# The store of the last graph's first tile, issued from ScalarE's queue

## The chip, the cores and the metric

The kernel runs on the 8 cores of one Trainium2 chip. Each core works on 4 of the 32 graphs and nothing passes between cores. The time is device microseconds of the slowest core. In this document ACT is ScalarE, DVE is VectorE, PE is TensorE, POOL is GpSimd and SP is SyncE, which computes nothing and issues DMAs.

## The reference

Two graph layers run one after the other, on `x` of 32 graphs x 256 nodes x 256 features, with a 0/1 adjacency per graph. Each reads a layer-normalised, rectified `x` and adds its result to `x`.

```python
h = jnp.maximum(_layernorm(x, axis=-1), 0.0)
x = x + _L0_gnn_ref(h, L0_gnn_W, L0_gnn_a, adj)      # graph attention, softmax over a masked 256x256 matrix
h = jnp.maximum(_layernorm(x, axis=-1), 0.0)
x = x + _L1_gnn_ref(h, adj, Wq, Wk, Wv, Wg, bg)      # 8-head attention, then a sigmoid gate
# the gate at the end of L1:
gate = jax.nn.sigmoid(jnp.concatenate([c, x], axis=2) @ Wg.T + bg)
return gate * x + (1.0 - gate) * c
```

## The kernel before

A core holds its four graphs in SBUF. A graph has 256 nodes, which are two tiles of 128 partitions (T = 2); a tile of output is 128 rows of 256 floats, 128 KB. Every engine runs a list of steps written out by hand, graph by graph and interleaved between graphs, and the lists meet only through semaphores. SP's list comes at the end of the kernel: loads of `x`, `adj`, its transpose and the weights; `spread_mask(g)`, which copies the mask between partitions in 12 small DMAs per graph; then the stores; then a wait for all stores.

The end of the program is what matters here. For the last graph (g = 3) the gate is worked out tile by tile: PE finishes the gate's product (line 344), ACT applies the sigmoid into `G` (line 704), DVE multiplies `D` by `G` (line 558) and adds `XC` into `OUT` (line 565), each once per tile, so `mix_product(3, 0); mix_product(3, 1); output(3, 0); output(3, 1)`. Each `output(3, t)` adds one to the semaphore `fin[3]`. On SP, `store(3, 0)` waits for `fin[3]` at 1 and issues the DMA of the first tile (line 839), and `store(3, 1)` waits for `fin[3]` at 2 and issues that of the second. The whole graph 2 is stored just before them by one DMA of 256 KB. Each DMA adds 16 to `out_done[g % 2]` when it has landed; SP's last steps (line 847) wait for `out_done[0]` at 32 and `out_done[1]` at 48 (graph 1 and the two tiles of graph 3), and then all engines meet at the end of the block (line 39).

ACT's list ends with `table(); gate_sigmoid(3, 0); gate_sigmoid(3, 1)`. Before the change every DMA of the kernel is issued by SP.

Of the kernel before, what the change touches and what calls it, by code (L numbers as in the profile page):

```python
# [13 lines left out]
def gnn_kernel(nc: bass.Bass, x, adj, adjt, w0, a0, wq, wk, wv, wg, bg, out):  # L14
# [19 lines left out]
    x_v, adj_v, adjt_v, out_v = rows(x), rows(adj), rows(adjt), rows(out)  # L34
# [4 lines left out]
    with ctx:  # L39
# [3 lines left out]
        def sbs(name, n, shape, dt):  # L43
            return [sb(f"{name}_{k}", shape, dt) for k in range(n)]
# [4 lines left out]
        def sems(name, n):  # L49
            return [sem(f"{name}_{k}") for k in range(n)]  # L50
# [33 lines left out]
        XC, OUT = sbs("XC", 2, [P, T, F], f32), sbs("OUT", 2, [P, T, F], f32)  # L84
# [34 lines left out]
        gd_made, fin = sems("gd_made", GRAPHS), sems("fin", GRAPHS)  # L119
        out_done = sems("out_done", 2)  # L120
# [4 lines left out]
        tiles = lambda t: slice(0, T) if t is None else slice(t, t + 1)  # L125
        upto = lambda g, t: T * g + (T if t is None else t + 1)
# [463 lines left out]
        def _(act):  # L590
# [15 lines left out]
            def inverse_std(k, g):  # L606
                act.wait_ge(ln_mv[k], g + 1)
                act.activation(lnv[:, k, g, :], mv[:, k, g, :, 1], ACT.Ln, bias=eps[:, 0:1]).then_inc(ln_log[k], 1)
                act.wait_ge(ln_log[k], g + 1)
                act.activation(rstd[:, k, g, :], lnv[:, k, g, :], ACT.Exp, scale=-0.5).then_inc(ln_rstd[k], 1)  # L610

            def features_out(g):
                act.wait_ge(h_t, g + 1)
                if g >= 2:
                    act.wait_ge(wh_mm, T * (g - 1))
                act.activation(flat(HT[g % 2][:, :, :]), ring["h", g][:, :], ACT.Copy).then_inc(h_out[g], 1)

            def product_out(t, g):
                act.wait_ge(wh_mm, T * g + t + 1)
                if t == 0:  # L620
                    act.wait_ge(ln_rstd[0], g + 1)
                    if g >= 2:
                        act.wait_ge(hp_mm, g - 1)
                act.activation(WH[g % 2][:, t, :], ring["wh", t, g][:, 0:F + 2], ACT.Copy, scale=rstd[:, 0, g, t:t + 1]).then_inc(wh_out, 1)

            def gat_leaky(g):
                act.wait_ge(sib_t, g + 1)
                if g >= 2:
                    act.wait_ge(hp_mm, g - 1)
                for t in range(T):  # L630
                    act.activation(E0[g % 2][:, t, :], ring["sib", g][:, 0:N], ACT.Prelu, bias=WH[g % 2][:, t, F + 1:F + 2],
                                   alpha=SLOPE).then_inc(e0_leaky, 1)

            def column_exps(g):
                act.wait_ge(e0_max, g + 1)
                for t in range(T):
                    last = act.activation(E0[g % 2][:, t, :], E0[g % 2][:, t, :], ACT.Exp, bias=nm0[:, g, t:t + 1], scale=-1.0,
                                          accum_out=rs0[:, g, t:t + 1])
                last.then_inc(e0_exp, 1)
# [23 lines left out]
            def value_out(g):  # L663
                act.wait_ge(v_mm, g + 1)
                act.activation(flat(V[g][:, :, :]), ring["v", g][:, :], ACT.Copy).then_inc(v_out, 1)
# [13 lines left out]
            def inverse_sum(o, g):  # L679
                own = LAST_FIRST and (o, g) == (FT - 1, GRAPHS - 1)  # L680
                if own:
                    act.wait_ge(sum_mm, 1)
                else:
                    act.wait_ge(pv_mm, FT * g + o + 1)
                if g:
                    act.wait_ge(c_out, FT * (g - 1) + o + 1)
                act.activation(RI[:, o, :], ring["sum" if own else "pv", o, g][:, N:2 * N], ACT.Ln).then_inc(r_log, 1)  # L687
                act.wait_ge(r_log, FT * g + o + 1)
                act.activation(RI[:, o, :], RI[:, o, :], ACT.Exp, scale=-1.0).then_inc(r_inv, 1)

            def gate_exp(g, t=None):
                act.wait_ge(z_mm, upto(g, t))
                if g >= 2:
                    act.wait_ge(gd_made[g - 2], T)
                act.activation(G[g % 2][:, :, :] if t is None else G[g % 2][:, t, :], two(ring["z", g, 0][:, :]) if t is None else ring["z", g, t][:, 0:F], ACT.Exp, scale=-1.0).then_inc(z_exp, step(t))

            def table():
                act.preload_act_table_set("sigmoid_and_others")

            def gate_sigmoid(g, t):  # L700
                act.wait_ge(z_mm, upto(g, t))
                if g >= 2:
                    act.wait_ge(gd_made[g - 2], T)
                act.activation(G[g % 2][:, t, :], ring["z", g, t][:, 0:F], ACT.Sigmoid).then_inc(s_made, 1)

            def gate_inverse(g, t=None):

                v = G[g % 2][:, tiles(t), :]
                act.wait_ge(g_cut, upto(g, t))
                act.activation(v, v, ACT.Ln, bias=1.0).then_inc(g_log, step(t))  # L710
                act.wait_ge(g_log, upto(g, t))
                act.activation(v, v, ACT.Exp, scale=-1.0).then_inc(g_made, step(t))

            features_out(0); features_out(1); inverse_std(0, 0); inverse_std(0, 1); product_out(0, 0)
            product_out(1, 0); inverse_std(0, 2); gat_leaky(0); product_out(0, 1); product_out(1, 1); column_exps(0)
            gat_leaky(1); weights(0); column_exps(1); sum_leaky(0); product_out(0, 2); product_out(1, 2)
# [9 lines left out]
            exps(7, 2); gate_exp(1); gate_inverse(0); exps(0, 3); exps(1, 3); inverse_sum(0, 2); exps(2, 3)  # L726
            exps(3, 3); gate_inverse(1); exps(4, 3); inverse_sum(1, 2); exps(5, 3); exps(6, 3); exps(7, 3)
            value_out(3); gate_exp(2); inverse_sum(0, 3); inverse_sum(1, 3); gate_inverse(2); table(); gate_sigmoid(3, 0)
            gate_sigmoid(3, 1)

        @block.gpsimd
        def _(pool):
# [71 lines left out]
        @block.sync  # L804
        def _(sp):
            def load_graph(g, *what):
                for name in what:
                    dst, src, signal = {"x": (X, x_v, x_in), "adjt": (ADJT, adjt_v, adjt_in), "adj": (ADJ, adj_v, adj_in)}[name]
                    sp.dma_start(dst[g][:, :, :], src[g]).then_inc(signal[g], 16)

            def load_w0():
                sp.dma_start(w0s[:, :, 0:F], cols(w0)).then_inc(w0_in, 16)

            def load_a0():
                sp.dma_start(a0r[:, :], a0.rearrange("n u -> u n")).then_inc(a0_in, 16)

            def load_weights(n):
                if n < 3:
                    sp.dma_start(raw[n][:, :, :], cols((wq, wk, wv)[n])).then_inc(w_in[n], 16)
                else:  # L820
                    to, half = ((raw[3], slice(FT, 2 * FT)), (wgc, slice(0, FT)))[n - 3]
                    sp.dma_start(to[:, :, :], cols(wg)[:, half, :]).then_inc(w_in[n], 16)

            def spread_mask(g):

                sp.wait_ge(m1_made[g], 1)
                if g >= 2:
                    sp.wait_ge(st_mm, FT * (g - 1))
                for c in range(HG):
                    for r in range(HG):  # L830
                        if r != c:
                            sp.dma_start(MR[g % 2][r * DK:(r + 1) * DK, c, :, :], M1[g][c * DK:(c + 1) * DK, :, :]).then_inc(mr_in[g], 16)

            def load_bias():
                sp.dma_start(bgs[:, :], bg).then_inc(bg_in, 16)

            def store(g, t=None):
                sp.wait_ge(fin[g], upto(0, t))
                sp.dma_start(out_v[g][:, tiles(t), :], OUT[g % 2][:, tiles(t), :]).then_inc(out_done[g % 2], 16)

            load_graph(0, "x"); load_graph(1, "x"); load_a0(); load_w0(); load_graph(2, "x"); load_graph(0, "adjt")
            load_graph(1, "adjt"); load_weights(0); load_graph(3, "x"); load_weights(1); load_graph(1, "adj")
            load_weights(3); load_graph(3, "adj"); load_weights(2); load_graph(2, "adjt"); load_graph(3, "adjt")
            load_weights(4); load_bias(); load_graph(0, "adj"); load_graph(2, "adj"); spread_mask(0); spread_mask(1)
            spread_mask(2); spread_mask(3); store(0); store(1); store(2); store(3, 0); store(3, 1)
            for k, stores in enumerate((2, 1 + T)):
                sp.wait_ge(out_done[k], 16 * stores)

# [34 lines left out]
```

## Time and profile before

| | us |
|---|---|
| median of 3 runs | 105.87 (105.51 to 106.5) |
| the profiled execution | 105.64 |
| its span, slowest core (core 5) | 103.8 |
| spans of the eight cores | 102.9 to 103.8 |
| time outside the span (105.64 - 103.8) | 1.8 |

| engine, core 5 | busy us | share of the span |
|---|---|---|
| PE matmul | 94.2 | 91% |
| DVE | 76.6 | 74% |
| ACT | 62.4 | 60% |
| POOL | 27.3 | 26% |

The span runs from the first to the last instruction of a core. Busy shares are means over the whole span. A row of the trace gives the start of an instruction in us from the span's start and how long it took; for a DMA that an engine issues this is the issue alone, and the landing of its data is given apart. A row with x2 or more merges instructions that follow each other, and its length runs from the first one's start to the last one's end.

### The profile page before, as it was taken

To read this page: it belongs to the slowest core of one execution; us is meant where nothing else is said; L and a number is where in the kernel's file an instruction comes from. 1 tells how busy PE (TensorE), PEld (TensorE's weight loads), DVE (VectorE), ACT (ScalarE), POOL (GpSimd) and SP (SyncE) were. 2 spreads that over 40 slices of the span, in tenths; PEclk is the share of its full clock that TensorE was granted. 3 is DMA by queue.
4 is the path that set the end of the run, shared out by engine and by line. 5 is a ranking of instruction groups with operands and counts; after the bars stand their busy time and mean duration, and the time that the engine had idled before them with its cause. 6 is when DMAs were issued, how large, how long until landed. Compare 5 with 4: busy or idle time off the path is not lost.

```text
span 103.8 us, 2745 instructions; the slowest of 8 cores (102.9 to 103.8 us)
## 1 busy us (share of the span) xinstructions
PE 94.2 (91%) x992; PEld 70.6 (68%) x992; DVE 76.6 (74%) x288; ACT 62.4 (60%) x143; POOL 27.3 (26%) x38
## 2 busy tenths in 40 slices
PE   1999989699999999999999999999999999999900
PEld 0339847477997996777957896965597559968600
DVE  1389489999999959789909599999406816788840
ACT  4024899779696643878368751034678499649600
POOL 5000009400001974383000099000000063660400
PEclk9999999999999999999999999999999999999985
DMA  2999899500002211111110000121000000033041
GB/s 32 277 250 258 176 310 346 173 2 0 6 11 55 57 39 51 54 48 43 54 51 13 6 0 13 51 56 39 6 0 0 6 0 0 0 110 101 3 166 39
DMA packets 8464, 7.53 MB, mean 73 GB/s; under 512 B 1281, under 2 KB 8449, under 8 KB 8450
## 3 DMA queue, kind: packets, MB, share of 16 engines
q1 hardware_dynamic: 8450, 7.35, 25.4%
q8 instruction: 8, 0.13, 0.6%
q14 instruction: 6, 0.05, 0.3%
HBM read 4.72 MB, written 1.05 MB: 56 GB/s over the span
## 4 chain that ended last, share of the span: by engine, by line
PE 81%; DVE 7%; DMA 3%; ACT 2%; issue 2%; DVEq 0%
PE bank L147 8%; PE bank L254 8%; PE bank L297 7%; PE bank L149 7%; PE bank L148 7%; PE bank L285 7%; PE bank L344 6%; PE bank L210 5%; PE bank L185 4%; DMA X<-in_x 3%; PE bank L280 3%; PE bank L310 3%; PE bank L277 3%; DVE XN L466 2%; PE bank L219 2%; PE bank L354 2%
## 5 line engine op out<-in xcount | busy, mean ns | idle before, releaser
L500 DVE CUSTOM_DVE_ANT_0 SM<-bank,MN 128x256 f32<-128x256 f32 x64 | 22.9, 417 | 1.4 <-PE bank L254 1.4
L677 ACT ACTIVATE PT<-bank 128x512 f32<-128x512 f32 x32 | 17.0, 601 | 4.5 <-PE bank L285 3.2
L784 POOL TENSOR_TENSOR PA<-PT 128x256 f32<-128x256 f32 x12 | 9.1, 772 | 37.4 <-ACT PT L677 37.3
L518 DVE TENSOR_TENSOR PA<-PT 128x256 f32<-128x256 f32 x20 | 8.8, 472 | 4.9 <-ACT PT L677 4.9
L254 PE MATMUL bank<-KT,QT 32*128 32x256 f32 x128 | 8.8, 393 | 0.2 <-issue 0.2
L185 PE MATMUL bank<-w0s,HT 128*128 128x258 f32 (+1 forms) x32 | 8.4, 389 | 0.4 <-DVE HT L444 0.4
L297 PE MATMUL bank<-PT,V 128*32 128x256 f32 x128 | 8.5, 384 | 0.0
L285 PE MATMUL bank<-QT,KT 32*128 32x256 f32 x128 | 8.3, 373 | 0.0
L452 DVE BATCH_NORM_STATS2 bst<-X 128x6 f32<-128x256 f32 x16 | 6.0, 416 | 2.9 <-DMA X<-in_x 1.5
L210 PE MATMUL bank<-WH,E 128*128 128x256 f32 x32 | 7.7, 384 | 0.1
L344 PE MATMUL bank<-wgc,C 128*128 128x256 f32 x32 | 7.6, 379 | 0.0
L157 PE MATMUL bank<-identb 128*128 128x512 bf16 x15 | 5.6, 487 | 2.1 <-POOL identb L740 2.1
L767 POOL TENSOR_SCALAR MN<-ADJ 128x512 bf16<-128x512 int32 x2 | 3.9, 1928 | 13.7 <-DMA ADJ<-in_adj 13.6
L254 PEld LDWEIGHTS bank<-KT,QT 32*128 32x128 f32 x128 | 6.0, 184 | 1.6 <-ACT QT L661 0.5
L185 PEld LDWEIGHTS bank<-w0s,HT 128*128 128x128 f32 x32 | 5.6, 190 | 1.9 <-issue 0.8
L210 PEld LDWEIGHTS bank<-WH,E 128*128 128x128 f32 x32 | 5.7, 189 | 1.6 <-issue 0.9
L285 PEld LDWEIGHTS bank<-QT,KT 32*128 32x128 f32 x128 | 6.3, 184 | 0.6
L344 PEld LDWEIGHTS bank<-wgc,C 128*128 128x128 f32 x32 | 5.8, 190 | 0.6
L297 PEld LDWEIGHTS bank<-PT,V 128*32 128x32 f32 x128 | 3.5, 109 | 3.4 <-issue 1.7
L775 POOL TENSOR_TENSOR WH<-WH,ri 128x512 f32<-128x512 f32 x2 | 2.1, 1040 | 13.9 <-DVE ri L483 13.9
L671 ACT ACTIVATE NMT<-bank 128x256 fp32r<-128x256 f32 x4 | 1.5, 382 | 6.7 <-PE bank L262 6.7
L687 ACT ACTIVATE RI<-bank 128x256 f32<-128x256 f32 x8 | 3.1, 382 | 4.1 <-PE bank L310 4.1
(125 smaller groups left out, 247.8 us busy)
## 6 DMA issues: line engine op xcount, KB each, us to landing
MR<-M SPq DMA_DIRECT2D x48, 32.0 KB, 1.9
X<-in_x SPq DMA_DIRECT2D x4, 256.0 KB, 4.4
ADJT<-in_adjt SPq DMA_DIRECT2D x4, 256.0 KB, 7.3
ADJ<-in_adj SPq DMA_DIRECT2D x4, 256.0 KB, 7.8
out_dram<-OUT SPq DMA_DIRECT2D x3, 256.0 KB, 2.5
w0s<-in_w SPq DMA_DIRECT2D x1, 256.0 KB, 4.5
raw<-in_wq SPq DMA_DIRECT2D x1, 256.0 KB, 7.8
raw<-in_wk SPq DMA_DIRECT2D x1, 256.0 KB, 9.7
```

The lines of the kernel that those rows point to most:

```text
L147: pe.matmul(ps, lh, rh, start=start and n == 0, stop=False)
L148: pe.matmul(ps, lh, rl, start=False, stop=False)
L185: last = pe.matmul(ps[:, 0:n], HT[g % 2][:, f, t * P:(t + 1) * P], w0s[:, f, 0:n], start=(f == 0), stop=(f == FT - 1))
L210: last = pe.matmul(ps[:, t * F:(t + 1) * F], E0[g % 2][:, j, t * P:(t + 1) * P], WH[g % 2][:, j, 0:F], start=(j == 0), stop=(j == T - 1))
L254: last = pe.matmul(ps[r][:, t * N:(t + 1) * N], QT[g % 2][d, o, t * P:(t + 1) * P], KT[g % 2][d, o, :], start=True, stop=True)
L285: last = pe.matmul(ps[r][:, t * N:(t + 1) * N], KT[g % 2][d, o, t * P:(t + 1) * P], QT[g % 2][d, o, :], start=False, stop=(t == T - 1))
L297: last = pe.matmul(ps[r * DK:(r + 1) * DK, 0:N], V[g][:, t, o * P + r * DK:o * P + (r + 1) * DK], PT[HG * o + r][:, t, :], start=(t == 0), ...
L344: last = pe.matmul(ring["zt", g, t], C[g % 2][:, half, t * P:(t + 1) * P], wgc[:, half, :], start=False, stop=(half == FT - 1 and (t + 1) ...
L500: last = dve.tensor_tensor_reduce(out=SM[u][:, t, :], in0=ring["s", u, g][:, t * N:(t + 1) * N], in1=MN[g][:, t, :], scale=-1.0, scalar=BI ...
L518: dve.tensor_tensor(PA[u][:, :], PT[u][:, 0, :], PT[u][:, 1, :], ALU.add).then_inc(p_add[FT * g + u // HG], 1)
L677: act.activation(flat(PT[u][:, :, :]), ring["st", u, g][:, :], ACT.Exp, scale=SCALE).then_inc(p_exp, 1)
L784: pool.tensor_tensor(PA[u][:, :], PT[u][:, 0, :], PT[u][:, 1, :], ALU.add).then_inc(p_add[FT * g + u // HG], 1)
```

## The change

The DMA of the last graph's first tile, `store(3, 0)`, is taken out of SP's list and put at the end of ACT's, with the same wait and the same semaphore to signal. SP keeps `store(3, 1)` and its final waits.

```diff
@@ ACT
+            def store(g, t):
+                act.wait_ge(fin[g], upto(0, t))
+                act.dma_start(out_v[g][:, tiles(t), :], OUT[g % 2][:, tiles(t), :]).then_inc(out_done[g % 2], 16)
+
-            gate_sigmoid(3, 1)
+            gate_sigmoid(3, 1); store(3, 0)
@@ SP
-            spread_mask(2); spread_mask(3); store(0); store(1); store(2); store(3, 0); store(3, 1)
+            spread_mask(2); spread_mask(3); store(0); store(1); store(2); store(3, 1)
```

The end of SP's program before, with the semaphores that each instruction waits for:

```order
L839 DMA out_dram<-OUT 128x2x256 [waits fin_0]
L839 DMA out_dram<-OUT 128x2x256 [waits fin_1]
L839 DMA out_dram<-OUT 128x2x256 [waits fin_2]
L839 DMA out_dram<-OUT 128x256 [waits fin_3] x2
L39 UNCONDITIONAL_BRANCH [waits out_done_1,out_done_0]
```

The same place of SP's program after the change (the lines are 4 further down in the file):

```order
L843 DMA out_dram<-OUT 128x2x256 [waits fin_0]
L843 DMA out_dram<-OUT 128x2x256 [waits fin_1]
L843 DMA out_dram<-OUT 128x2x256 [waits fin_2]
L843 DMA out_dram<-OUT 128x256 [waits fin_3]
L39 UNCONDITIONAL_BRANCH [waits out_done_1,out_done_0]
```

One of the two DMAs of 128x256 has left; nothing else of SP's program has moved. The end of ACT's program after the change, from the last graph-2 gate steps on:

```order
L710 ACTIVATE G<-G 128x512 [waits g_cut]
L712 ACTIVATE G<-G 128x512 [waits g_log]
L698 ACT_TABLE_LOAD
L704 ACTIVATE G<-bank 128x256 [waits gd_made_1,z_mm] x2
L716 DMA out_dram<-OUT 128x256 [waits fin_3]
L39 UNCONDITIONAL_BRANCH
```

The DMA of line 716 is new and is the last thing before the branch to the end of the block; the rows above it stand as before. The programs of PE, DVE and POOL are unchanged.

## Rows read from the trace of the kernel before

**Rows 1.** The cores: span and granted TensorE clock of each.

```profile
core 5: 103.8 us, clock 0.984
core 6: 103.6 us, clock 1.000
core 7: 103.4 us, clock 0.986
```

**Rows 2.** The chain that ended last, core 5, its last four rows.

```profile
97.75 0.39 ACT G L704
98.24 0.39 DVE D L558
99.02 0.42 DVE OUT L565
99.43 0.33 DVEq L39
```

**Rows 3.** Timeline of core 5: DVE's two last outputs, then ACT's last work.

```profile
99.02 0.75 DVE L565 TENSOR_TENSOR OUT<-D,XC 128x256 f32<-128x256 f32 x2
...
97.75 0.82 ACT L704 ACTIVATE G<-bank 128x256 f32<-128x256 f32 x2 [0.74 <-PE bank L344]
```

**Rows 4.** Timeline of core 5, SP: the last three issues, each in its own stretch.

```profile
97.96 0.37 SPq L839 DMA_DIRECT2D out_dram<-OUT  x1
...
99.46 0.34 SPq L839 DMA_DIRECT2D out_dram<-OUT  x1
...
100.24 0.34 SPq L839 DMA_DIRECT2D out_dram<-OUT  x1
```

**Rows 5.** SP's waits on core 5, 97 to 104 us: total, times, longest.

```profile
SPq L847 <- DMA out_dram<-OUT: 2.7, 1, 2.7
SPq L839 <- DVE OUT L565: 1.4, 1, 1.4
```

**Rows 6.** Timeline of SP, 99 to 103 us, cores 6 and 7: both last stores.

```profile
100.29 1.12 SPq L839 DMA_DIRECT2D out_dram<-OUT  x2
...
98.75 1.12 SPq L839 DMA_DIRECT2D out_dram<-OUT  x2
```

**Rows 7.** Timeline of core 5, SP, elsewhere: mask copies, and first two loads.

```profile
37.27 8.02 SPq L832 DMA_DIRECT2D MR<-M  x13
...
0.73 0.96 SPq L809 DMA_DIRECT2D X<-in_x  x2
```

**Rows 8.** DMA view of core 5, 101.0 to 102.4 us: queues, packets, share of 16 engines.

```profile
DMA packets 137, 0.13 MB, mean 94 GB/s; under 512 B 15, under 2 KB 136, under 8 KB 136
...
q14 instruction: 1, 0.01, 6.0%
```

**Rows 9.** DMA view of core 5, 102.3 to 103.0 us.

```profile
DMA packets 9, 0.01 MB, mean 12 GB/s; under 512 B 1, under 2 KB 9, under 8 KB 9
```

**Rows 10.** DMA view: instruction packet of core 6 (101.7-102.4 us), core 7 (100.2-102.0 us).

```profile
q14 instruction: 1, 0.01, 5.1%
...
q14 instruction: 1, 0.01, 5.9%
```

**Rows 11.** DMAs of core 5: landing after issue, for stores, bias, first load.

```profile
DMA to landing us min/median/max: 1.7/2.2/3.1
...
bgs<-in_bg SPq DMA_DIRECT2D x1, 1.0 KB, 7.1
...
X<-in_x SPq DMA_DIRECT2D x1, 256.0 KB, 3.5
```

**Rows 12.** All instructions of line 39 on core 5: ACT's and SP's drains.

```profile
L39 ACTq DRAIN  x1: 412/412/412, 98.2 to 98.2; - x1
...
L39 SPq DRAIN  x1: 7/7/7, 103.6 to 103.6; - x1
```

## The prediction

> **What bounds the kernel now.** PE is busy for 91% of the span, but this change touches nothing that PE does, so the page's busy shares are read only to set them aside. The list of cores comes first: they end within 0.9 us of each other, and cores 5 and 6 within 0.2 us [rows 1], so a change at the very end must act on all cores to show in the time of the slowest. The chain that ended last comes second. It runs through ACT's sigmoid, DVE's product and DVE's output, and its last row ends at 99.43 + 0.33 = 99.76 us [rows 2], while the span is 103.8 us [rows 1]. The reader should see that 4 us are missing behind it: no engine computes there. What fills them is the DMA tail, and it is read from SP's own rows.
>
> DVE's first output runs from 99.02 to 99.44 [rows 2], and the pair from 99.02 to 99.77 [rows 3]. SP issues the store of graph 2 at 97.96, that of tile (3, 0) at 99.46, and that of tile (3, 1) at 100.24 [rows 4]. The first of the two small stores therefore leaves 0.02 us behind its data. The second leaves 100.24 - 99.77 = 0.47 us behind its data: it isn't waiting for DVE any more. In the list of waits, SP waits once for DVE's output, not twice (1.4 us), and then 2.7 us for the last landing [rows 5]. The last store is late because SP was still occupied with the one before it. The issue of that one shows 0.34 us, but from its start to the next start are 100.24 - 99.46 = 0.78 us. The other cores show the same distance: the two stores together take 1.12 us on core 6 and on core 7, which is 0.78 + 0.34 [rows 6]. What fills the 0.44 us between the end of one issue and the start of the next isn't shown by a row. Elsewhere issues follow each other more closely: 13 mask copies take 8.02 us, 0.62 us each, and the first two loads take 0.96 us together, 0.48 us each [rows 7]. So 0.78 us is the spacing of these two stores, and I take it to be a property of the pair on one queue.
>
> So the path that ends the program is: DVE's second output at 99.77, SP free at 100.24, landing after 3.1 us (the longest of the three stores) [rows 11] at 103.34, then 103.8 - 103.34 = 0.46 us of waits and the meeting of the engines.
>
> **The change part by part.** It removes one DMA from SP's list, adds one to ACT's, and moves no other instruction.
>
> On SP, the wait for `fin[3]` at 2 is now reached right behind the store of graph 2, whose issue ends at 97.96 + 0.37 = 98.33. Even with 0.78 us for that one, SP stands ready at 98.74, which is 1.03 us ahead of DVE's second output at 99.77. So the last store leaves as the first of the pair does now, 0.02 us behind its data: at 99.79 in place of 100.24. That is 0.45 us earlier. The least it can be is 0, if the distance is not SP's own but that of a part behind both queues; the most that issuing can give is 0.47 us, since the store can't leave ahead of its data.
>
> On ACT, the new DMA stands behind the second sigmoid, which ends at 97.75 + 0.82 = 98.57 [rows 3]. Its wait ends at 99.44, so ACT is ready 0.87 us early and nothing of its own is queued behind it but the end of the block. ACT's drain, which starts at 98.2 now, moves behind the issue; SP's is at 103.6 [rows 12], so about 3.5 us cover it. Without that cover the issue would cost 0.34 to 0.78 us. ACT has issued no DMA in this kernel, so what one costs there is not in the trace. The nearest rows are SP's: 0.34 us for the same shape [rows 4] and 0.62 us for a mask copy [rows 7]. I take 0.34 us since it is the same transfer; either is off the path.
>
> The data of tile (3, 0) must still land before SP's last wait ends. It is issued at 99.46 as before. The end after the change is expected at 103.34 - 0.45 = 102.89, so it has 102.89 - 99.46 = 3.43 us to land. Three stores landed in 1.7 to 3.1 us, and the kernel's first load, of twice the size and on a queue that nothing had used, in 3.5 us [rows 11]. So it is covered in all but the last of these, and that one would cost 0.07 us. The bytes stay the same. Both tiles together were in flight before as well, one 0.78 us behind the other and now 0.33 us behind (DVE's two ends). The queue moved past is SP's alone; POOL issues no DMA.
>
> The third part isn't in the diff. The last store took 3.1 us to land where another took 1.7 us [rows 11]. In the stretch from 101.0 to 102.4 us one packet of the instruction queue takes 6.0% of 16 engines, which is 0.060 x 16 x 1.4 = 1.34 us on one engine [rows 8]. After 102.3 only nine packets are left: eight of data, one under 512 B, the share of a single DMA engine (128 rows / 16 = 8) [rows 9]. One engine loaded instructions for 1.34 us, and its share of the tile waited behind that. On core 6 the packet took 0.051 x 16 x 0.7 = 0.57 us and on core 7 0.059 x 16 x 1.8 = 1.70 us [rows 10]. If this packet keeps its distance to SP's last issue, the whole tail moves 0.45 us and nothing else changes. I count it so, at 0. If it comes at the same time as now, or behind the tile, the tile may get past it: that is a rival below.
>
> The rule of the Trainium skill that speaks against more than this is in "DMA: Bandwidth & Descriptors", section "Issuing engines are not separate DMA queues": DMAs started from several engines run on the same 16 DMA engines, and only the sequencer's time for starting them is saved, usually little beside the transfer. The rows agree on the size, 0.45 us of issue beside 3.1 us to landing; the sum by the rule is the same sum, with no credit for a second queue.
>
> The sum: -0.45 (issue) + 0 (ACT) + 0 (landing) + 0 (instruction packet) = -0.45 us. Against the profiled execution that is 105.64 - 0.45 = 105.19 us. That execution stands 0.23 us under the median of the runs, 105.87, so a median of new runs is expected at 105.87 - 0.45 = 105.42, and I say 105.4 us.
>
> **The rivals.**
>
> No gain, because the distance of 0.78 us is not SP's own. The first store's descriptors may be made in a place that both queues share. Then SP's issue of the second waits until 99.46 + 0.78 = 100.24 although it is another queue, and the time stays at 105.9 us. For it speaks that SP's visible issue ends at 99.80 and the next still starts only at 100.24, so something behind the issue is occupied. Against it: back-to-back copies elsewhere come every 0.48 to 0.62 us. The Trainium skill, "Trace Analysis", section "DMA Instruction — HWDGE (DVE, Sync)", describes such a part: the descriptor generator is shared by the sequencers and locked by one at a time, and the wait for the lock lies inside the profiled issue. By that rule the last store's row would start at 99.79 and be longer than 0.34 us; no run before the change can show it, since one engine alone issued.
>
> More gain, because the instruction packet no longer stands ahead of the tile's last share. From issue to span's end core 6, with the short packet, took 103.6 - (100.29 + 0.78) = 2.5 us, core 5 took 103.8 - 100.24 = 3.56 us and core 7 103.4 - (98.75 + 0.78) = 3.9 us [rows 1, 4, 6]. If every core needed only core 6's time, core 6 itself would be the slowest, as it issues last: 101.07 - 0.45 + 2.5 = 103.1 against 103.8, a gain of 0.7 us; if core 6 too gained its packet's time, up to 0.57 us more, 1.27 us. The times are 105.87 - 0.7 = 105.2 and 104.6 us. For it: one instruction fewer on SP shifts where SP's program is loaded. Against: the packet came between the last issue and the landing on all three cores that I read.
>
> Slower, because a store from ACT lands late. It decides once the landing takes more than 3.43 + 0.45 = 3.88 us from its issue. The slowest small transfer in the trace is the bias load, 1 KB in 7.1 us [rows 11], though behind loads of a whole graph. At that price tile (3, 0) lands at 99.46 + 7.1 = 106.56, and the end is 106.56 + 0.46 = 107.0 in place of 103.8: 105.87 + 3.2 = 109.1 us. Half way, at 5.3 us, it is 107.3 us.
>
> **How the numbers follow.** The forecast, the issue moved and the packet as it is: 55%. No gain: 17%. More gain: 20%, of which a quarter reaches 1.06 us. Slower through ACT's landing: 8%, most of it over 1%. The range is 104.6 to 106.3 us: from the largest gain by the packet to the no-gain case with the spread of the runs above it (105.51 to 106.5). About 1% of this kernel, 1.06 us, is what a measurement can tell from no change. By the cases: faster by over 1% 5%, within 1% 88%, slower by over 1% 7%.
>
> **What would show it.** In the changed kernel's profile SP's last issue should start 0.02 us behind DVE's second output, and ACT's new DMA 0.02 us behind the first. The stretch from SP's last issue to the span's end should be as before on each core, 2.5 to 3.9 us, and the instruction packet should again lie between them. If SP's last issue starts on time but is 0.8 us long, the shared part is right. If the last wait on SP ends more than 3.4 us behind ACT's issue with SP's own tile long landed, ACT's queue is at fault. The prediction is wrong if the stretch from SP's last issue to the end grows by as much as the issue came forward, or if the median moves by over 1%.

## The result, and the profile after

The change is made as described and gains more than forecast.

| | before | after |
|---|---|---|
| median, 20 runs each | 105.78 us | 104.97 us |
| ratio, with its 95% interval | 1 | 0.9918 [0.9900, 0.9936] |
| profiled execution | 105.64 us | 105.59 us |

0.82% of 105.78 is 0.87 us (the two medians are 0.81 us apart), where 0.45 us were forecast. It is still within 1%. The profiled execution of the changed kernel is one of its slower ones, and its slowest core is core 4, which lost its time elsewhere. Its page, the cores, the wait ahead of line 185 and the load of `w0s`:

```profile
span 103.8 us, 2745 instructions; the slowest of 8 cores (101.9 to 103.8 us)
...
q10 hardware_dynamic: 144, 0.13, 0.4%
...
PE 81%; DMA 6%; DVE 5%; ACT 2%; issue 2%; SPq 1%; DVEq 0%
...
L185 PE MATMUL bank<-w0s,HT 128*128 128x258 f32 (+1 forms) x32 | 9.6, 431 | 1.6 <-DMA w0s<-in_w 1.2
...
w0s<-in_w SPq DMA_DIRECT2D x1, 256.0 KB, 6.4
```

The new queue, q10, carries the 144 packets of ACT's store. In the chain DMA has 6% of the span, because the load of `w0s` landed late on this core and PE waited for it at the start; its granted clock from 10 to 14 us was 0.78 there, where it was 1.00 on core 5. That is nothing that the change touches. So the spans can't be compared whole; what can is the end of each core's program. Core 5 after the change, from the list of cores, then the timelines of DVE, ACT and SP:

```profile
core 5: 102.7 us, clock 1.000
...
99.09 0.75 DVE L565 TENSOR_TENSOR OUT<-D,XC 128x256 f32<-128x256 f32 x2
...
97.83 0.81 ACT L704 ACTIVATE G<-bank 128x256 f32<-128x256 f32 x2 [0.74 <-PE bank L344]
99.54 0.38 ACTq L716 DMA_DIRECT2D out_dram<-OUT  x1
...
99.87 0.34 SPq L843 DMA_DIRECT2D out_dram<-OUT  x1
```

DVE's second output ends at 99.09 + 0.75 = 99.84 and SP's last issue starts at 99.87, 0.03 us behind it; before it was 0.47 us [rows 3, 4]. ACT's issue takes 0.38 us. The list of SP's waits on core 5, then the landing of SP's tile and of ACT's, issued at 99.9 and 99.5:

```profile
SPq L851 <- DMA out_dram<-OUT: 2.0, 1, 2.0
...
DMA to landing us min/median/max: 2.3/2.3/2.3
```

The last wait has fallen from 2.7 to 2.0 us [rows 5], though it begins 0.37 us earlier, and SP's last tile lands 2.3 us behind its issue where it took 3.1 us [rows 11]. That second part wasn't forecast. The DMA view of core 5 shows it, first 101.4 to 101.6 us, then 101.7 to 103.0 us:

```profile
q14 instruction: 1, 0.01, 19.4%
...
DMA packets 0, 0.00 MB, mean 0 GB/s; under 512 B 0, under 2 KB 0, under 8 KB 0
```

The instruction packet now starts after 101.4 us, and behind 101.7 us no data packet starts at all, where before the share of one DMA engine was left over behind the packet [rows 9]. It took 0.194 x 16 x 0.2 = 0.62 us here. A long one does no harm there: on core 2 it takes 1.53 us after the change, and the tail is 2.61 us.

All eight cores, each from its timelines, its DMA view and the list of cores, in us (**lag**: DVE's end to SP's last issue; **tail**: from that issue to the span's end; **packet**: its start behind that issue):

| core | 0 | 1 | 2 | 3 | 4 | 5 | 6 | 7 | mean |
|---|---|---|---|---|---|---|---|---|---|
| before, lag | 0.47 | 0.47 | 0.47 | 0.47 | 0.47 | 0.47 | 0.47 | 0.47 | 0.47 |
| before, tail | 2.91 | 2.92 | 2.74 | 3.08 | 2.88 | 3.54 | 2.57 | 3.84 | 3.06 |
| before, packet | 0.68 | 0.79 | 1.00 | 0.89 | 0.64 | 0.80 | 0.67 | 0.75 | 0.78 |
| after, lag | 0.03 | 0.03 | 0.03 | 0.03 | 0.03 | 0.03 | 0.03 | 0.03 | 0.03 |
| after, tail | 2.86 | 2.93 | 2.61 | 2.70 | 2.29 | 2.79 | 2.81 | 2.96 | 2.74 |
| after, packet | 1.47 | 1.53 | 1.44 | 1.65 | 1.81 | 1.60 | 1.44 | 1.75 | 1.59 |

Of 0.76 us between DVE's end and the span's end (0.47 + 3.06 against 0.03 + 2.74), 0.44 us are the issue and 0.32 us the tail. The longest tail has gone from 3.84 to 2.96 us, and the time is that of the slowest core. What core 5 shows is not its own. In the kernel before, exactly nine data packets are left on six of the cores when the instruction packet ends (14 on core 2 and 26 on core 6, where it is shortest), and the first of them starts at that moment. In the changed kernel none is left then on any core.

The table holds a clue. Behind the last issue the packet is once 0.78 and once 1.59 us, but counted from the *other* small store of the kernel before, the one at 0.78 us ahead, it is 0.78 + 0.78 = 1.56 us there. The issue of store (3, 0) in the kernel before and the issue of store (3, 1) in the changed one are the same instruction of SP by count. This gave theory A: the packet belongs to a place in SP's program. The rivals are B, that the gain comes from having two queues, and C, that the packet follows another engine's end.

### The profile page after: what moved, and what is told of

The parts are those of the page before. It is cut to its first block, busy times and chain, and to the rows that moved or that the text cites. A ratio compares the mean times of both kernels' runs of the same rounds, so it can differ in the third digit from the quotient of the medians.

```text
span 103.8 us, 2745 instructions; the slowest of 8 cores (101.9 to 103.8 us)
## 1 busy us (share of the span) xinstructions
PE 95.7 (92%) x992; PEld 71.9 (69%) x992; DVE 75.8 (73%) x288; ACT 62.4 (60%) x143; POOL 27.4 (26%) x38
## 4 chain that ended last, share of the span: by engine, by line
PE 81%; DMA 6%; DVE 5%; ACT 2%; issue 2%; SPq 1%; DVEq 0%
PE bank L147 8%; PE bank L254 8%; PE bank L297 7%; PE bank L149 7%; PE bank L148 7%; PE bank L285 7%; PE bank L344 6%; DMA w0s<-in_w 6%; PE bank L185 6%; PE bank L210 5%; PE bank L280 3%; PE bank L310 3%; PE bank L277 3%; PE bank L354 2%; PE bank L219 2%
## 5 line engine op out<-in xcount | busy, mean ns | idle before, releaser
L185 PE MATMUL bank<-w0s,HT 128*128 128x258 f32 (+1 forms) x32 | 9.6, 431 | 1.6 <-DMA w0s<-in_w 1.2
L185 PEld LDWEIGHTS bank<-w0s,HT 128*128 128x128 f32 x32 | 6.4, 217 | 3.4 <-DMA w0s<-in_w 2.1
L616 ACT ACTIVATE HT<-bank 128x512 f32<-128x512 f32 x2 | 1.2, 598 | 8.9 <-PE bank L165 8.9
L477 DVE CUSTOM_DVE_ANT_0 E<-E,M 128x256 f32<-128x256 f32 x8 | 3.1, 421 | 3.5 <-ACT E L631 3.4
```

The lines of the kernel that those rows point to most:

```text
L185: last = pe.matmul(ps[:, 0:n], HT[g % 2][:, f, t * P:(t + 1) * P], w0s[:, f, 0:n], start=(f == 0), stop=(f == FT - 1))
```

## The experiments

Every experiment was compared with the kernel before on the same chip, in 5 rounds. A table of all of them stands at the end of this section.

**One more instruction on SP, ahead of the stores.** The stores stay as in the kernel before:

```diff
-            spread_mask(2); spread_mask(3); store(0); store(1); store(2); store(3, 0); store(3, 1)
+            spread_mask(2); spread_mask(3); sp.wait_ge(c_made, 7); store(0); store(1); store(2); store(3, 0); store(3, 1)
```

> Edit: the kernel before, with one more instruction in SP's list ahead of the stores (a wait that has long been met); both last stores stay on SP. Theory A (the instruction packet belongs to a place in SP's program: in the kernel before it starts 1.4 to 1.8 us behind the issue of store (3, 0), in the changed kernel as far behind that of store (3, 1), which is the same count of instructions): the packet now starts about 1.5 us behind the issue of the store of graph 2, ahead of both small tiles; SP's last issue stays 0.47 us behind DVE's output, but the stretch from it to the span's end falls from a mean of 3.05 us to about 2.7 us, and the time to 0.996 to 0.997 of the kernel before. Theory B (the shorter tail comes from two queues instead of one): tail 3.05 us, ratio 1.000. Theory C (the packet follows DVE's or ACT's end): packet stays where it is, ratio 1.000.

Measured: 0.9943 [0.9921, 0.9965], tail 2.66 us. Timelines of core 0, DVE and SP, then the DMA view from 99.3 to 99.5 us:

```profile
98.62 0.75 DVE L565 TENSOR_TENSOR OUT<-D,XC 128x256 f32<-128x256 f32 x2
...
99.06 0.82 SPq L839 DMA_DIRECT2D out_dram<-OUT  x2
...
q14 instruction: 1, 0.01, 9.7%
```

The packet starts between 99.3 and 99.5, ahead of the data of both tiles, as A expected and B and C did not. But the ratio is below the 0.996 to 0.997 that A gave, because A had missed something that is in the second row. The two stores on one queue take 0.82 us together, with a second issue of 0.42 us, so on core 0 they start 0.40 us apart, as on every core, where they had started 0.78 us apart. SP's last issue is 0.09 us behind DVE's output (mean of the cores), with no second queue. The distance that I had taken for a property of two stores on one queue was the place in the program too: between one certain instruction of SP and the next there are 0.38 us.

The packet isn't out of the way on every core. On cores 1, 3, 5, 6 and 7 it ends only when data of the first tile is moving. On four of these, all but core 6, SP's second issue is drawn out as well, on core 1 to 1.11 us:

```profile
L839 SPq DMA_DIRECT2D out_dram<-OUT x2: 345/728/1112, 99.8 to 100.2; - x2
```

There the packet starts 0.05 to 0.07 us behind the start of this issue, and the issue ends 0.13 us behind the packet's end. The tails of these four cores are 2.71 to 2.95 us, those of the other four 2.33 to 2.70 us. What ties the issue to the packet isn't shown.

**The same instruction in the changed kernel.** The same edit, in the changed kernel.

> Edit: the changed kernel, with the same one more instruction in SP's list ahead of the stores. Theory A: the packet moves from behind SP's last store to 1.5 us behind the store of graph 2, ahead of both tiles; it was no longer in the way, so the time is as the changed kernel's, 0.992 of before (0.990 to 0.994), with a tail of 2.7 us. Theory B: 0.992 as well. Theory C: 0.992.

Measured: 0.9915 [0.9884, 0.9946], packet 0.1 us behind SP's last issue, tail 2.79 us. All three theories expected this ratio, so it doesn't tell them apart. The tail is no shorter than the changed kernel's 2.74 us; what the packet costs at this place, the kernels with two more instructions below show.

**The instruction behind the stores.** The control for the instruction itself:

```diff
-            ... store(2); store(3, 0); store(3, 1)
+            ... store(2); store(3, 0); store(3, 1); sp.wait_ge(c_made, 7); sp.wait_ge(x_in[0], 16)
```

The two waits make one instruction more: the page counts 2746 in place of 2745.

> Edit: the kernel before, with the one more instruction on SP behind its last store instead of ahead of it (a wait long met, ahead of the final waits). It is the control for the instruction itself. Theory A (place in SP's program): nothing ahead of the stores moves, so SP's last issue is again 0.47 us behind DVE's second output, the instruction packet about 0.8 us behind that issue, and the ratio 0.998 to 1.002. Rival (any additional instruction on SP, or a different length of its program, is what helped): ratio 0.994 as with the instruction ahead.

Measured: 1.0000 [0.9975, 1.0025]. Timeline of core 0, DVE and SP, then the DMA view from 100.8 to 100.9 us:

```profile
98.92 0.75 DVE L565 TENSOR_TENSOR OUT<-D,XC 128x256 f32<-128x256 f32 x2
...
99.37 1.14 SPq L839 DMA_DIRECT2D out_dram<-OUT  x2
...
q14 instruction: 1, 0.01, 85.5%
```

The pair takes 1.14 us again and the packet starts behind 100.8, 0.7 us behind the last issue. With 0.855 x 16 x 0.1 = 1.37 us it is as long as the one on core 5 before. So it is where the instruction stands that counts, not that it is there.

**Two more instructions ahead of the stores**, in the kernel before and in the changed one:

```diff
-            ... spread_mask(0); spread_mask(1)
-            spread_mask(2); spread_mask(3); store(0); ...
+            ... spread_mask(0); sp.wait_ge(c_made, 7); spread_mask(1)
+            spread_mask(2); spread_mask(3); sp.wait_ge(c_made, 7); store(0); ...
```

> Edit: the kernel before, with two more instructions on SP ahead of the stores; both small stores on SP. Theory A: the packet moves by one more DMA, to about 1.9 us behind the store of graph 1 (near 95.4 us), out of the tail altogether; SP's last issue 0.05 to 0.1 us behind DVE's output, as with one instruction; ratio 0.991 to 0.994, a little under the 0.9943 of one instruction since there the packet still lay beside the data of tile (3, 0). If the distance from DVE's end to the last issue comes back to 0.47 us, theory A is wrong.

> Edit: the changed kernel, with the same two more instructions on SP. Against the kernel before with two more it differs by the change alone, with the packet out of the way in both. Theory A: the change is then worth only the 0.06 us between an issue 0.09 us and one 0.03 us behind DVE's output, so ratios within 0.001 of each other, 0.990 to 0.993. Rival (the second queue is worth its 0.45 us by itself): this one 0.004 lower than the other.

Measured: 0.9908 [0.9886, 0.9931] and 0.9904 [0.9883, 0.9926], medians 104.58 and 104.57 us. The lags are 0.09 and 0.03 us, the tails 2.49 us in both. With the packet out of the way in both, the change is worth nothing that can be measured, where B needed a ratio 0.004 lower: theory B is refuted. The timeline of SP on core 0 of the kernel before with two more shows the pair in 0.82 us again:

```profile
99.31 0.82 SPq L839 DMA_DIRECT2D out_dram<-OUT  x2
```

**The two stores exchanged between the queues.** In the changed kernel:

```diff
-            gate_sigmoid(3, 1); store(3, 0)
+            gate_sigmoid(3, 1); store(3, 1)
-            ... store(2); store(3, 1)
+            ... store(2); store(3, 0)
```

> Edit: the two small stores exchanged between the queues: SP issues tile (3, 0) and ACT tile (3, 1). Theory A: the issue of (3, 1) is as early as in the changed kernel, but the packet again starts 1.5 us behind (3, 0), which is 1.2 us behind (3, 1); the last tile's data moves 0.8 to 1.2 us behind its issue, so it mostly gets past and now and then doesn't: ratio 0.992 to 0.996. Theory B (two queues alone matter): 0.992.

Measured: 0.9992 [0.9970, 1.0014]: nothing gained, where I had expected 0.992 to 0.996. Timeline of core 2, then its DMA view from 100.6 to 100.8 and from 102.0 to 103.4 us:

```profile
98.78 0.75 DVE L565 TENSOR_TENSOR OUT<-D,XC 128x256 f32<-128x256 f32 x2
99.23 0.34 SPq L843 DMA_DIRECT2D out_dram<-OUT  x1
99.57 0.37 ACTq L716 DMA_DIRECT2D out_dram<-OUT  x1
...
q14 instruction: 1, 0.01, 41.5%
...
DMA packets 9, 0.01 MB, mean 6 GB/s; under 512 B 1, under 2 KB 9, under 8 KB 9
```

This is the most telling run. The last issue is as early as in the changed kernel, 0.04 us behind DVE's 99.53. But the packet starts after 100.6, about 1.5 us behind store (3, 0) as in the kernel before, and lasts 0.415 x 16 x 0.2 = 1.33 us, to 101.9 at the least. Nine packets start only behind that: the share of one DMA engine again, this time on ACT's queue, q10. The tail is 3.57 us in the mean, and the 0.44 us gained at the issue are lost in it. In this kernel an earlier issue alone is worth nothing while the packet stays where it was.

**The same with one more instruction on SP ahead of the stores.**

> Edit: the kernel with tile (3, 0) on SP and tile (3, 1) on ACT, with one more instruction on SP ahead of the stores. Without it the packet came 1.2 us behind the last issue and the last share landed 1 us behind the others (ratio 0.9992). Theory A: the packet moves ahead of it, to about 1.9 us behind the store of graph 2, the last share lands with the others, and the ratio falls to 0.990 to 0.993. Rival (a last store from ACT is slow by itself): ratio stays at 0.999.

Measured: 0.9942 [0.9922, 0.9962], packet 0.1 us behind the last issue, tail 2.43 us. DMA view of core 2, from 99.4 to 99.6 us, and from 101.3 to 102.4 us:

```profile
q14 instruction: 1, 0.01, 9.7%
...
DMA packets 0, 0.00 MB, mean 0 GB/s; under 512 B 0, under 2 KB 0, under 8 KB 0
```

The left-over share is gone, so a last store from ACT isn't slow by itself. The ratio lies above the expected 0.990 to 0.993, though its interval reaches into it, and this tail is the shortest of all. In its profile DVE ends at 99.88 us in the mean of the cores, against 99.57 us in that of the changed kernel with one more. But one profile each doesn't show a difference of the kernels ahead of the tail: the changed kernel's own profile has 99.96 us. Why the ratio isn't lower stays open.

**One store for both tiles**, from SP:

```diff
-            ... store(2); store(3, 0); store(3, 1)
+            ... store(2); store(3)
-            for k, stores in enumerate((2, 1 + T)):
+            for k, stores in enumerate((2, 2)):
```

> Edit: the kernel before, but both tiles of graph 3 stored by one DMA of 256 KB from SP once both are ready; ACT issues nothing. It takes away the second issue and so tests the 0.45 us without a second queue. SP's last issue should start 0.03 us behind DVE's second output. If the issue distance of 0.78 us on one queue was the cost, the time is under before although twice the bytes move behind the last output: burst 0.6 us longer than for one tile in place of 0.3 us, so a tail of 2.9 to 3.2 us and a ratio of 0.995 to 0.999. If issuing was never on the path, 1.000 to 1.005.

Measured: 0.9965 [0.9940, 0.9989]. The issue is 0.03 us behind DVE's output, the packet 1.88 us behind it, the tail 3.11 us. All as expected: twice the bytes behind the last output cost 0.4 us against the changed kernel's tail of 2.74.

**Both small stores from ACT:**

```diff
-            gate_sigmoid(3, 1); store(3, 0)
+            gate_sigmoid(3, 1); store(3, 0); store(3, 1)
-            ... store(2); store(3, 1)
+            ... store(2)
```

> Edit: both small stores issued by ACT, none by SP; SP's program is one instruction shorter than in the changed kernel. It moves the instruction packet the other way: later instead of earlier. Theory A: the place in SP's program at which the packet is called for now lies behind SP's wait for the landings, so the packet comes only when the data has landed (about 2.5 us or more behind the last issue) and the last share lands with the others; the two issues on one queue stand 0.40 us apart, as SP's did with the packet away, so ACT's second issue is about 0.1 us behind DVE's output. Stretch from DVE's end to the span's end 2.5 to 2.7 us, ratio 0.990 to 0.993. Rival (two stores on one queue cost 0.78 us between them): 0.47 us behind DVE's output, ratio 0.995 to 0.997.

Measured: 0.9938 [0.9915, 0.9962], a little over what was expected. Core 0, timeline of ACT, then the DMA view from 103.2 to 103.4 us, then SP's rows of line 39:

```profile
99.89 0.86 ACTq L716 DMA_DIRECT2D out_dram<-OUT  x2
...
q14 instruction: 1, 0.01, 16.6%
...
L39 SPq COMPARE_BRANCH  x1: 33/33/33, 102.6 to 102.6; - x1
```

ACT's two issues start 0.86 - 0.44 = 0.42 us apart, and the packet comes after the landings, here even after the span. Both are as A expected. The price is at a place that I hadn't reckoned with: SP's wait for the landings (line 851) ends at 102.14 and its next instruction starts at 102.60, 0.46 us later, where in the changed kernel on the same core the wait ends at 102.54 and the next instruction starts at 102.63, 0.09 us later. The gap has moved with the place in the program, from between the stores to behind the wait, where it is on the path again. So the stretch from DVE's end to the span's end is 2.95 us in place of the 2.5 to 2.7 expected.

**The changed kernel and the changed kernel with two more, side by side.**

> Edit: none, the changed kernel on the same chip as the next one, to compare the two. Ratio 0.990 to 0.994 as in its first measurement; packet 1.4 to 1.8 us behind SP's last issue, when most of the tile's data has moved.

> Edit: the changed kernel with two more instructions on SP, once more, beside the changed kernel. Its stretch from DVE's end to the span's end was 2.52 us in the mean of the cores against 2.77 us. If that holds, it is 0.002 lower in ratio than the changed kernel, 0.2 us; if the packet 1.4 to 1.8 us behind the issue is harmless, the two are equal.

Measured: 0.9918 [0.9894, 0.9942] and 0.9910 [0.9885, 0.9934]. The tails are 2.68 and 2.46 us, 0.22 us apart as before, but the times don't tell the two apart. Which is faster stays open.

| kernel | packet behind SP's instruction | stores apart | lag | tail | ratio |
|---|---|---|---|---|---|
| before | store (3, 0) | 0.78 | 0.47 | 3.06 | 1 |
| before, one more behind | store (3, 0) | 0.80 | 0.49 | 3.07 | 1.0000 |
| exchanged | store (3, 0) | two queues | 0.03 | 3.57 | 0.9992 |
| one store | the last DMA | one | 0.03 | 3.11 | 0.9965 |
| changed | store (3, 1), the last DMA | two queues | 0.03 | 2.74 | 0.9918 |
| both on ACT | the wait for landings | 0.42 | 0.11 | 2.84 | 0.9938 |
| before, one more | store of graph 2 | 0.40 | 0.09 | 2.66 | 0.9943 |
| changed, one more | store of graph 2 | two queues | 0.03 | 2.79 | 0.9915 |
| exchanged, one more | store of graph 2 | two queues | 0.03 | 2.43 | 0.9942 |
| before, two more | store of graph 1 | 0.40 | 0.09 | 2.49 | 0.9908 |
| changed, two more | store of graph 1 | two queues | 0.03 | 2.49 | 0.9904 |

Times in us, lag and tail as means over the eight cores of the profiled execution, for both stores on ACT from ACT's last issue.

## Why the prediction was right and where it was wrong

**The issue.** Right in what it did: ACT's store leaves 0.03 us behind the first output and SP's 0.03 us behind the second, 0.44 us earlier than before. ACT's issue took 0.38 us against 0.34 us from SP's row. The landing of ACT's tile, 2.3 us, was covered by the 3.43 us as argued, and q10 was no slower than q1.

**The cause of the distance.** Wrong. I took 0.78 us "to be a property of the pair on one queue". It is not: with one instruction more ahead, the same pair on the same queue stands 0.40 us apart. 0.38 us of the distance belong to a place in SP's program. I had the row that should have stopped me, the 0.62 us of a mask copy and the 0.48 us of a load [rows 7] (half of the row's length; from start to start the two loads are 0.5 us apart), and wrote that no row showed what filled the gap, but then gave it a cause all the same.

**The instruction packet.** Here the sum failed: "If this packet keeps its distance to SP's last issue, the whole tail moves 0.45 us and nothing else changes. I count it so, at 0." Measured, the term is -0.32 us in the mean tail and more for the slowest core. And it isn't one term beside another. The exchanged kernel has the earlier issue with the packet left in its old place, 1.5 us behind store (3, 0), and gains nothing. The end of the kernel before was set on its slow cores by the packet: it started at about 101.04 on core 5, took 1.34 us, and only then came the last nine packets [rows 8, 9]. In this kernel the issue counts only once the packet is out of the way.

**The rivals.** "More gain" is what took place, at 105.2 and 20%, on the ground that was given: one instruction fewer on SP shifts where its program is loaded. Its time, 0.7 us less, is nearer to the measured 0.87 us than the forecast's 0.45 us. I counted against it that the packet stood between the last issue and the landing on three cores, which says where it is and nothing of what ties it there; its distance to both stores on all eight cores would have said no more, as they stand 0.78 us apart on each. The argument for it, that the edit makes SP's program shorter ahead of its last store, was about the cause and should have weighed more. "No gain" through a shared part behind both queues is out: on core 5 ACT's issue lasts until 99.92 and SP's starts at 99.87 and is 0.344 us long, no longer than with nothing beside it. The rule of the Trainium skill, "Perfetto Trace Analysis", section "DMA Instruction — HWDGE (DVE, Sync)", that a wait for the shared generator lies inside the profiled issue, isn't contradicted; 0.05 us of overlap test it little. "Slower" through ACT's landing did not occur.

**The range** of 104.6 to 106.3 us holds 104.97 us, by the rival's bound and not by the forecast's own.

The rule of the Trainium skill from "DMA: Bandwidth & Descriptors", section "Issuing engines are not separate DMA queues", that starting DMAs from several engines saves only the sequencer's time, proves more to the point than I made it: with the packet out of the way the second queue is worth 0.06 us of lag and no time that can be measured. Another page of the Trainium skill bears on what was found. "Runtime: NRT & Kernel Launch", section "Instruction fetch mechanics", says that a sequencer fetches its program in blocks by a DMA queue of its own while it runs the block before, and that crossing from one block to the next is "mostly hidden". The packets on q14 agree that a program is fetched while it runs, but they aren't SP's alone as far as the trace shows: one at 97.6 us on core 5 stands there before and after the change. The second part depends on the place: on SP what I take for the crossing took 0.38 us, hidden where SP waits anyway (behind the store of graph 1 or 2, or behind its last store) and bare between the last two stores or behind the last wait.

## What to carry to other kernels

Where an edit adds or takes away an instruction on an engine, look for the packets of the instruction queues and the gaps in that engine's issues near the places that end last, and compare with a kernel that has the same count of instructions and not the edit. A kernel's last microseconds are sensitive to this: two waits that had long been met, placed ahead of the stores, gained 0.92% without the change. And a term of a sum that is set to 0 because nothing is known of it needs its own bound and its own experiment.

## What the runs showed of the hardware

- SP's program has a place at which the next instruction starts 0.38 us later than it would, and an instruction packet starts on q14 behind the store there: in the mean of the cores 1.56 to 1.59 us behind the issue of a store of 128 KB (before, changed, exchanged; 1.4 to 2.0 us on single cores) and 1.88 us behind that of 256 KB (one store). It moved by one instruction for each that was added or taken away, over five positions.
- That packet keeps one DMA engine from the others' work for 0.3 to 1.7 us. The last nine packets of a store of 128 KB, one engine's share, start only when it ends, and the store then lands late: by up to 3.84 - 2.49 = 1.35 us against the tail without the packet (core 7 before, the mean with two more instructions). In the kernel before this share is what is left on six cores and in the exchanged kernel on all eight; in the changed one, where the packet starts as the data is done, it is on none.
- Another packet on q14, at 97.56 us on core 5 of the kernel before, didn't move with SP's program: it is at 97.62 us after the change. Which engine's program it loads isn't shown.
- Two small stores issued back to back on one queue start 0.40 us apart on SP and 0.42 us apart on ACT; ACT's first issue takes 0.36 to 0.38 us, SP's 0.34 us. Where a packet runs beside it, SP's second issue can take 0.84 to 1.11 us instead of 0.42 us (cores 1, 3, 5 and 7 of the kernel before with one more).
- That the gap of 0.38 us is the sequencer's wait for its next block is an inference from the fact that gap and packet move together. What they wait for inside isn't shown by a row.
